# Stage ends of a recurrent kernel written to PSUM and copied back by ScalarE

## The edit

VectorE's addition at the end of a stage now writes to one of two PSUM banks (`q_end`), one for each group. From there ScalarE takes tanh, copies q into SBUF and takes the square of the group; the square was taken of both groups at once. VectorE and GpSimd wait for the copies (`q_kept`) where they waited for the addition. In the last stage there is no copy: VectorE makes the same addition a second time, into `U`, for the clip. Each `lanes` tensor now has a whole bank of 512 columns, of which 128 are used.

```diff
-        lanes = [psum(f"lanes{g}", PER * LANES) for g in range(G)]
+        lanes = [psum(f"lanes{g}") for g in range(G)]
+        q_end = [psum("q_end_low"), psum("q_end_high")]
...
+        q_kept, u_ready = by_stage("q_kept"), sem("u_ready")
...
+        def end_of(g):
+            return q_end[g][:, 0:PER * B].rearrange("p (c b) -> p c b", b=B)
...
         # scalar engine, each stage
-                    made = U if s == 3 else Q[s + 1]
                     for g in range(G):
                         eng.wait_ge(q_ready[g][s], step)
-                        eng.activation(of_group(act_words[after % 2], g)[:, :, 0, :], of_group(made, g), ACT.Tanh)\
+                        eng.activation(of_group(act_words[after % 2], g)[:, :, 0, :], end_of(g), ACT.Tanh)\
                            .then_inc(act_ready[g][after], 1)
+                        if s < 3:
+                            eng.copy(of_group(Q[after], g), end_of(g)).then_inc(q_kept[s], 1)
+                            eng.activation(of_group(square[after], g), end_of(g), ACT.Square)\
+                               .then_inc(square_ready[after], 1)
                     if s == 3:
                         eng.wait_ge(q_clipped, clips)
-                    eng.activation(square[after][:, :, :], Q[after][:, :, :], ACT.Square)\
-                       .then_inc(square_ready[after], 1)
+                        eng.activation(square[0][:, :, :], Q[0][:, :, :], ACT.Square).then_inc(square_ready[0], 1)
...
         # vector engine, add_lanes
-                made = U if s == 3 else Q[s + 1]
-                eng.scalar_tensor_tensor(of_group(made, g), current_of(g), AHEAD[s],
+                eng.scalar_tensor_tensor(end_of(g), current_of(g), AHEAD[s],
                                          of_group(base[s], g), ALU.mult, ALU.add).then_inc(q_ready[g][s], 1)
+                if s == 3:
+                    eng.scalar_tensor_tensor(of_group(U, g), current_of(g), AHEAD[s],
+                                             of_group(base[s], g), ALU.mult, ALU.add).then_inc(u_ready, 1)
...
-                eng.wait_ge(q_ready[1][0], step)
+                eng.wait_ge(q_kept[0], halves)
                 make_m(m2, p2, Q[1], m2_ready)
                 make_rest(1, 1, step)
-                make_cubic(1, step)
+                make_cubic(1, step, halves)
...
-                eng.wait_ge(q_ready[1][2], step)
+                eng.wait_ge(q_kept[2], halves)
                 eng.tensor_tensor(gain_three[:, :, :], Q[3][:, :, :], Q[0][:, :, :], ALU.subtract)\
                    .then_inc(gain_three_ready, 1)
...
-                eng.wait_ge(q_ready[1][3], step)
+                eng.wait_ge(u_ready, halves)
                 eng.wait_ge(out_made, step)
                 eng.tensor_scalar(Q[0][:, :, :], U[:, :, :], -CLAMP, CLAMP,
```

More of the change, by code:

```diff
@@ L174, in to_low @@
                 for j in range(J):
-                    mm = eng.matmul(lanes[0][j * LANES:j * LANES + B, :], act_words[s % 2][:, k, 0, :],
+                    mm = eng.matmul(lanes[0][j * LANES:j * LANES + B, 0:PER * LANES], act_words[s % 2][:, k, 0, :],
                                     whole[:, k, j, :, :].rearrange("p c i -> p (c i)"),
@@ L183, in to_high @@
                 for j in range(J):
-                    mm = eng.matmul(lanes[1][j * LANES:j * LANES + PARTS * B, :], held,
+                    mm = eng.matmul(lanes[1][j * LANES:j * LANES + PARTS * B, 0:PER * LANES], held,
                                     parts[w][:, k, j, :, :].rearrange("p c i -> p (c i)"),
@@ L277, in take_round @@
                     step = count(r * ROUND + (t + 1))
-                    for g in range(G):
-                        eng.wait_ge(q_ready[g][0], step)
+                    eng.wait_ge(q_kept[0], count((r * ROUND + (t + 1)) * 2))
                     eng.tensor_tensor(gain_one[:, :, :], Q[1][:, :, :], Q[0][:, :, :], ALU.subtract)\
                        .then_inc(gain_one_ready, 1)
-                    for g in range(G):
-                        eng.wait_ge(q_ready[g][1], step)
+                    eng.wait_ge(q_kept[1], count((r * ROUND + (t + 1)) * 2))
                     eng.tensor_tensor(gain_two[:, :, :], Q[2][:, :, :], Q[0][:, :, :], ALU.subtract)\
@@ L313, in _ @@
             for g in range(G):
-                eng.memset(lanes[g][:, :], 0.0).then_inc(lanes_turned[g][0], 1)
+                eng.memset(lanes[g][:, 0:PER * LANES], 0.0).then_inc(lanes_turned[g][0], 1)
             eng.wait_ge(bias_loaded, 16)
@@ L341, in make_last, with make_cubic @@
                                   ALU.subtract).then_inc(parts_ready[g][s], 1)
-            def make_cubic(s, step):
-                eng.wait_ge(square_ready[s], step)
+            def make_cubic(s, step, halves):
+                eng.wait_ge(square_ready[s], step if s == 0 else halves)
                 eng.scalar_tensor_tensor(cubic[s][:, :, :], square[s][:, :, :], -3.0, Q[s][:, :, :],
@@ L361, in take_lanes @@
                 eng.wait_ge(lanes_ready[g][s], step)
-                eng.transpose(of_group(turned, g).rearrange("p c r -> p (c r)"), lanes[g][:, :])\
+                eng.transpose(of_group(turned, g).rearrange("p c r -> p (c r)"), lanes[g][:, 0:PER * LANES])\
                    .then_inc(lanes_turned[g][(s + 1) % STAGES], 1)
@@ L397, in _ @@
                 after = eng.snap(step + 1)
+                halves = eng.snap(t * 2 + 2)
                 make_rest(1, 0, step)
-                make_cubic(0, step)
+                make_cubic(0, step, halves)
                 eng.wait_ge(force_ready, step)
@@ L442, in _ @@
                 eng.wait_ge(p3_ready, step)
-                eng.wait_ge(q_ready[1][1], step)
+                eng.wait_ge(q_kept[1], halves)
                 make_m(m3, p3, Q[2], m3_ready)
                 make_rest(1, 2, step)
-                make_cubic(2, step)
+                make_cubic(2, step, halves)
                 make_last(1, 2, step)
@@ L475, in _ @@
                    .then_inc(gain_ready, 1)
-                make_cubic(3, step)
+                make_cubic(3, step, halves)
                 make_last(1, 3, step)
```

## What the kernel has to compute

```python
def _derivative(q, p, drive, coupling, bias):
    i_couple = jnp.tanh(q) @ coupling.T
    dq = q - q ** 3 / 3.0 - p + drive + i_couple + bias
    dp = EPSILON * (q + ALPHA - BETA * p)
    return (dq, dp)

def _rk4_step(q, p, drive, coupling, bias):
    dq1, dp1 = _derivative(q, p, drive, coupling, bias)
    dq2, dp2 = _derivative(q + 0.5 * DT * dq1, p + 0.5 * DT * dp1, drive, coupling, bias)
    dq3, dp3 = _derivative(q + 0.5 * DT * dq2, p + 0.5 * DT * dp2, drive, coupling, bias)
    dq4, dp4 = _derivative(q + DT * dq3, p + DT * dp3, drive, coupling, bias)
    q_next = q + DT / 6.0 * (dq1 + 2 * dq2 + 2 * dq3 + dq4)
    p_next = p + DT / 6.0 * (dp1 + 2 * dp2 + 2 * dp3 + dp4)
    return (jnp.clip(q_next, -CLAMP, CLAMP), jnp.clip(p_next, -CLAMP, CLAMP))

drive_tbn = jnp.swapaxes(input_drive_seq, 0, 1)          # x, 512 steps
(_, _), q_trace_tbn = jax.lax.scan(scan_fn, (cond, cond), drive_tbn)
return x + jnp.swapaxes(q_trace_tbn, 0, 1)
```

## The kernel as it stood

| | |
|---|---|
| time, median of 3 (lowest to highest) | 6738.38 us (6736.85 to 6738.66) |
| profiled execution, its own time | 6737.03 us |
| its span | 6735.2 us |
| PE busy | 6688.0 us (99%) |
| PEld busy | 6340.8 us (94%) |
| DVE busy | 5540.6 us (82%) |
| ACT busy | 1307.0 us (19%) |
| POOL busy | 1237.3 us (18%) |

### Its profile

The page is one execution under the profiler, slowest core; times in us unless marked ns, Lnnn a source line. Parts: engine busy times, 40 slices in busy tenths (PEclk is TensorE's granted clock), DMA queues, the critical chain, the costliest instruction groups (busy, mean ns, idle before and its releaser), DMA issues.

```text
span 6735.2 us, 720527 instructions
## 1 busy us (share of the span) xinstructions
PE 6688.0 (99%) x327680; PEld 6340.8 (94%) x327680; DVE 5540.6 (82%) x33302; ACT 1307.0 (19%) x6164; POOL 1237.3 (18%) x3588
## 2 busy tenths in 40 slices
PE   8999999999999999999999999999999999999999
PEld 7999999999999999999999999999999999999999
DVE  7888888888888888888888888888888888888888
ACT  2111111111111111111111111111111111111111
POOL 1111111111111111111111111111111111111111
PEclk9999999999999999999999999999999999999999
DMA  0000000000000000000000000000000000000000
GB/s 30 5 5 6 5 5 5 6 5 5 5 5 6 5 5 5 6 5 5 5 5 6 5 5 5 5 6 5 5 5 6 5 5 5 5 6 5 5 5 5
DMA packets 39463, 37.90 MB, mean 6 GB/s; under 512 B 4640, under 2 KB 37408, under 8 KB 39456
## 3 DMA queue, kind: packets, MB, share of 16 engines
q1 hardware_dynamic: 39456, 37.80, 1.8%
HBM read 21.01 MB, written 16.78 MB: 6 GB/s over the span
## 4 chain that ended last, share of the span: by engine, by line
PE 99%; issue 0%; DVE 0%; SPq 0%; DMA 0%; POOL 0%; POOLq 0%
PE lanes L175 59%; PE lanes L184 41%; DMA bias_col<-in_L_cond_bias 0%; DVE parts L328 0%; DVE left L325 0%; SPq L152 0%; SPq L153 0%; SPq L150 0%; POOL last_force L291 0%; POOLq L52 0%; DVE p L389 0%; DVE p L320 0%; DVE turned L362 0%; DVE bias_wide L317 0%
## 5 line engine op out<-in xcount | busy, mean ns | idle before, releaser
L175 PE MATMUL lanes<-whole,act_words 128*8 128x128 f32 x131072 | 4338.2, 273 | 40.6 <-DVE parts L328 27.2
L175 PEld LDWEIGHTS lanes<-whole,act_words 128*8 128x8 f32 x131072 | 3190.2, 89 | 386.4 <-ACT act_words L241 341.5
L184 PE MATMUL lanes<-parts,act_words 128*24 128x128 bf16 x196608 | 3495.9, 219 | 2.4 <-issue 2.4
L184 PEld LDWEIGHTS lanes<-parts,act_words 128*24 128x24 bf16 x196608 | 3197.8, 93 | 3.6 <-issue 2.8
L362 DVE STREAM_TRANSPOSE turned<-lanes 128x128 f32<-128x128 f32 x4096 | 1280.8, 313 | 482.1 <-PE lanes L175 398.8
L241 ACT ACTIVATE act_words<-Q 128x32 f32<-128x32 f32 x3072 | 704.9, 229 | 4004.6 <-DVE Q L381 4004.6
L334 DVE TENSOR_TENSOR act_words<-act_words 128x32 f32<-128x32 f32 x4097 | 873.7, 213 | 533.6 <-ACT act_words L241 520.9
L340 DVE TENSOR_TENSOR act_words<-act_words 128x32 f32<-128x32 f32 x4097 | 738.3, 180 | 0.0
L368 DVE TENSOR_REDUCE current<-turned 128x32 f32<-128x96 f32 x2048 | 543.0, 265 | 0.0
L385 DVE SCALAR_TENSOR_TENSOR m<-p,Q 128x64 f32<-128x64 f32 x2048 | 455.2, 222 | 106.6
L241 ACT ACTIVATE act_words<-U 128x32 f32<-128x32 f32 x1024 | 234.8, 229 | 1404.8 <-DVE U L381 1404.8
(11 more groups left out here) (32 smaller groups left out, 2101.8 us busy)
## 6 DMA issues: line engine op xcount, KB each, us to landing
x_in<-in_x SPq DMA_DIRECT2D x128, 128.0 KB, 2.1
out<-x_out SPq DMA_DIRECT2D x128, 128.0 KB, 1.7
whole<-in_L_cond_coupling SPq DMA_DIRECT2D x8, 256.0 KB, 5.8
rows<-in_L_cond_coupling SPq DMA_DIRECT2D x8, 256.0 KB, 5.9
Q<-in_cond SPq DMA_DIRECT2D x1, 32.0 KB, 1.7
bias_col<-in_L_cond_bias SPq DMA_DIRECT2D x1, 4.0 KB, 6.2
```

The lines of the kernel that those rows point to most:

```text
L175: mm = eng.matmul(lanes[0][j * LANES:j * LANES + B, :], act_words[s % 2][:, k, 0, :], whole[:, k, j, :, :].rearrange("p c i -> p (c i)"), ...
L184: mm = eng.matmul(lanes[1][j * LANES:j * LANES + PARTS * B, :], held, parts[w][:, k, j, :, :].rearrange("p c i -> p (c i)"), start=(k, w) ...
```

## A guess before measuring

The prediction took the ring of TensorE products, VectorE turn and addition, and ScalarE tanh to bound each stage. It summed 6738 - 45 (2,048 x 22 ns) + 8 for later q = 6701 us, range 6640 to 6805.

## Timing with the edit

Faster: a run takes 0.72% less time than it did.

The changed kernel takes 6688.79 us, median of 4 runs (6687.2 to 6690.25), against 6737.66 us for the kernel before, run beside it. The ratio is 0.9928, with a 95% interval of 0.9915 to 0.994: 48.9 us or 0.7% faster.

The account below looks back on a forecast made before the run.

Parts of the forecast that it names:

- the ring through the low group's tanh: Every stage: TensorE's low-half products, VectorE's turn and addition, ScalarE's tanh, next stage; weight loads waited 341.5 us on tanh.
- The net of the two prices: Stage end in PSUM: VectorE's addition +0 to 20 ns, ScalarE's tanh 30 to 40 ns less; net 22 ns less a stage.
- The strongest way to a slower kernel: VectorE's PSUM write takes 60 ns longer: ring +51 us, extra VectorE work about 15, giving 6804 us; slower had chance 0.36.
- the gain is 2,048 times the net: All 2,048 stages, the step's end included: each gives back 22 ns of TensorE's wait on tanh, 45 us.
- the later q costs 8 us a kernel: Step's end: an additional 0.11 us addition and the third stage's packed sequence leave about 0.015 us a step, 8 us.
- the idle 0.37 us ahead of the turn: VectorE's idle time before the turn absorbs q's later arrival from ScalarE's copy in two stages.

## Review

### Why the prediction was right, and where its sum was off

**The main cause.** The kernel became 48.9 us faster (6737.7 to 6688.8) because the low group's end of a stage goes through PSUM: tanh takes 197 ns from there against 229 from SBUF, and VectorE's addition 200 ns against 192. Both lie in the ring that sets the pace of a stage (TensorE's sums, VectorE's transpose and addition, ScalarE's tanh, TensorE's next weight loads), so that an inner stage went from 3.252 to 3.226 us. With everything else of the change kept and only the two stage ends put back into SBUF, the kernel took 6766.6 us, 78 us more. With the low end in PSUM and the high end in SBUF it took 6717.5 us, the other way round 6740.9. So the low end is worth 49 to 52 us and the high end 26 to 29, while the rest of the change costs 29: the gain is the low end's because the other two parts cancel.

**That the ring through the low group's tanh bounds the kernel: right.** TensorE is 99% busy on the page, and yet the idle time before its float32 weight loads fell from 386.4 to 337.1 us, by what the kernel gained. From the transpose of one stage to that of the next, the first two stretches of a step had their full gain with the low end alone in PSUM (3.226 and 3.228 us); with the high end alone they had little or none (3.244 and 3.252).

**The net of the two prices: right in kind, a little small.** The prediction took 30 to 40 ns off tanh and put 0 to 20 on the addition, and summed with 22 ns net, a little under the 25 between the middles of the two. The groups show -32 and +8, net 24. No row of the kernel before priced either term, so the way the time went was a bet on tanh, and the forecast gave it little more than even odds (0.52). The strongest way to a slower kernel, a write 60 ns longer and 6804 us, rested on a price that was measured at 8. The Trainium skill, in "Perfetto Trace Analysis", section "Optimizing Scalar/DVE Operations", gives ScalarE an overhead of ~93 ns on SBUF and ~51 on PSUM, as time for which the engine is busy. These differ by 42 ns, and the trace agrees: tanh is 32 ns shorter from PSUM, and the next ScalarE instruction starts 43 ns sooner after it (93 ns after tanh's start against 136). The same section gives VectorE ~60 ns on SBUF and ~125 on PSUM; the write of a result took 8 to 9 ns more here, with the inputs still in SBUF, and the measurement decides. No run had the addition read from PSUM.

**That the gain is 2,048 times the net: wrong step, right by chance.** The prediction counted the wait at the step's end like the inner ones. There TensorE does not wait for tanh alone: its first weight loads of a step start 1.26 us after the last group of loads of the step before began, in every kernel run here, whether tanh is ready sooner or not. So only 0.008 us came through where the inner stages gained 0.033 between tanh and the loads (0.323 to 0.315, and 0.281 to 0.248). What that stretch gained instead is a wait in the middle of the stage, where TensorE had waited for the high group's tanh: first to last group of loads went from 2.071 to 2.036 us. With a later turn against it, the stretch gained 0.020 us, near the 0.022 of the sum, by another path.

**That the later q costs 8 us a kernel: right size, half of the reason.** The prediction set 0.015 us a step against the gain, for an additional addition at the step's end and the packed sequence of the third stage. The turn of a step's first stage does come 0.017 us later (0.358 to 0.375 us after the last loads began), 9 us in all. But the third stage loses nothing, 3.228 us from its turn to the next, and with the copies taken from ScalarE the kernel took 6688.1 us, with the same late turn (0.378). What all kernels with that delay share is the second addition ahead of the clip, which moves the clip from 0.23 to 0.33 us behind the high group's addition, close to the 0.11 us that the prediction gave the addition. No run took that addition away alone, so this last link is read from the timeline.

**What the prediction had no term for.** It left the high group's tile without a price, and took the idle 0.37 us ahead of the turn to absorb q's later arrival by way of ScalarE's copies. That holds only with the high group's end in PSUM. With both stage ends in SBUF the copies cost 22 us: 6766.6 us with them, 6744.1 with a second VectorE addition in their place. VectorE then waits for the high group's copy and reaches the turn of the fourth stage late, a stretch of 3.300 us against 3.255. With the high end in PSUM the waits for the copy are 0.06 us shorter, and that suffices to hide it. The forecast lies only 12 us off (6701 against 6689) partly by luck: the sum left out the high end's 26 to 29 us of gain, and of the 29 us that the rest of the change costs it had 8, so that most of the two omissions cancels. That each `lanes` tensor, into which TensorE writes its sums, now has a bank of its own is worth nothing: that alone took 6737.7 us.

### What to carry to other kernels

A busy engine can still be paced by a ring of short operations on other engines: add up the ring's pieces on the timeline of one stage, and look at the idle time before the engine's first instruction of a stage, not at its busy share. Where VectorE hands a small tile to ScalarE in such a ring, a tile in PSUM saved 24 ns a hand-over here, but the copy back to SBUF has readers of its own, and whether it is free depends on the slack of the engine that waits for it (here 22 us or nothing). When a change has several parts, put one operand back at a time: the parts here were worth -49 to -52, -26 to -29, 0 and +29 us, which the total alone hides.

### What the runs showed of the hardware that was not expected

VectorE's write of a 128 x 32 float32 result to PSUM took 8 to 9 ns more than to SBUF (192 to 200 and 187 to 196 ns), and 6 to 8 more than in the changed kernel with both ends put back into SBUF (194 and 188 ns). ScalarE's reads from PSUM were shorter by 32 ns for tanh (229 to 197) and 21 for a copy (201 to 180). The square showed only 6 (224 to 218) while it came right behind a copy; in the two kernels without the copies it took 192 ns from PSUM and 214 to 215 from SBUF. So a duration on the page also depends on the instruction ahead. Without the copies, from PSUM and then from SBUF:

```profile
L250 ACT ACTIVATE square<-q_end_low 128x32 f32<-128x32 f32 x1536 | 295.1, 192 | 0.0
...
L250 ACT ACTIVATE square<-q_end_low 128x32 f32<-128x32 f32 x1536 | 328.8, 214 | 0.0
```

After tanh from PSUM the next ScalarE instruction started 93 ns after tanh's start, after tanh from SBUF 136, so that the engine is free for the next one 43 ns sooner.

The end of a step on TensorE's loop has a floor. From the timeline of the changed kernel:

```profile
3006.65 1.06 PEld L191 LDWEIGHTS lanes<-parts,act_words 128*24 128x24 bf16 x68
...
3007.91 0.78 PEld L182 LDWEIGHTS lanes<-whole,act_words 128*8 128x8 f32 x32 [0.20 <-ACT act_words L247]
```

And from the kernel with both ends in SBUF, whose turn was late and which had less time from tanh to the loads at this place (0.283 us against 0.315):

```profile
3001.11 1.06 PEld L191 LDWEIGHTS lanes<-parts,act_words 128*24 128x24 bf16 x68
...
3002.37 0.78 PEld L182 LDWEIGHTS lanes<-whole,act_words 128*8 128x8 f32 x32 [0.20 <-ACT act_words L247]
```

Both are 1.26 us. The profile names tanh as the releaser of this 0.20 us wait, but tanh's time moved and the wait did not. It is the place where TensorE goes back to the start of the loop, and the changed kernel's trace has a record of that branch:

```profile
L200 PEldq COMPARE_BRANCH  x512: 76/208/229, 46.3 to 6683.0; - x171
```

Its median is 208 ns, and it begins 0.15 us before the last weight loads of a step are done. The next loads start 0.14 us after the end of the branch, in all eight kernels. That the branch sets the wait is read from this order of records; no run unrolled the loop to show what a step takes without it. The Trainium skill, in "Advanced Engine Details and Errata", section "Control Flow Timing", puts a compare-and-branch at ~108 ns, about half of the 208 measured here, and the measurement decides.
